# Experts of a four-layer graph network run in two halves of four graphs, in 256-row tiles, with every loop unrolled

**Trace summary.** The page is one execution under the profiler, slowest core; times in us unless marked ns, Lnnn a source line. Parts: engine busy times, 40 slices in busy tenths (PEclk is TensorE's granted clock), DMA queues, the critical chain, the costliest instruction groups (busy, mean ns, idle before and its releaser), DMA issues.

```text
span 976.2 us, 24907 instructions
## 1 busy us (share of the span) xinstructions
PE 831.6 (85%) x7229; PEld 718.3 (74%) x7230; DVE 662.4 (68%) x2342; ACT 525.6 (54%) x1193; POOL 507.0 (52%) x749
## 2 busy tenths in 40 slices
PE   1999999998999960499998048988899899999997
PEld 1777777776778750277776038888899799999997
DVE  7557877775877677287788256777775666666663
ACT  1646776675677740377776001333334666666664
POOL 3324777775877677942222677777760322222220
PEclk9979999998999995699999568989989899999999
DMA  8640423404060014586662136868666200000011
GB/s 355 247 174 1 195 90 139 201 26 192 27 264 31 27 49 129 190 300 218 215 199 114 54 98 196 250 198 252 202 207 195 87 2 28 19 12 33 1 43 45
DMA packets 53761, 129.43 MB, mean 133 GB/s; under 512 B 8791, under 2 KB 34135, under 8 KB 51610
## 3 DMA queue, kind: packets, MB, share of 16 engines
q1 hardware_dynamic: 42346, 101.23, 29.7%
q0 software_dynamic: 11312, 27.02, 8.0%
HBM read 103.05 MB, written 25.17 MB: 131 GB/s over the span
## 4 chain that ended last, share of the span: by engine, by line
PE 60%; POOL 19%; issue 10%; DVE 8%; DMA 1%; SPq 1%; ACT 1%; DVEq 0%; POOLq 0%; ACTq 0%
POOL work L830 12%; PE ps L1088 12%; PE ps L1353 9%; PE ps L691 5%; PE ps L701 5%; PE ps L1375 4%; PE ps L1363 3%; PE ps L1076 3%; PE ps L1098 3%; POOL expert_rows L510 3%; PE ps L1369 3%; PE ps L956 2%; PE ps L683 2%; PE ps L1071 2%; PE ps L1364 1%
## 5 line engine op out<-in xcount | busy, mean ns | idle before, releaser
L956 PE MATMUL ps<-work,adjT 128*128 128x128 f32 x1024 | 132.1, 285 | 39.4 <-DVE work L902 39.4
L956 PEld LDWEIGHTS ps<-work,adjT 128*128 128x128 f32 x1024 | 126.9, 202 | 39.6 <-issue 39.6
L510 POOL DMA_INDIRECT expert_rows<-work x128 | 133.4, 1042 | 36.2 <-issue 31.2
L1353 PE MATMUL ps<-work,adjT 128*128 128x129 f32 x1024 | 133.7, 285 | 20.1 <-DVE work L1221 20.1
L830 POOL DMA_INDIRECT work<-expert_out,work x128 | 127.8, 999 | 44.0 <-issue 37.3
L1353 PEld LDWEIGHTS ps<-work,adjT 128*128 128x128 f32 x1024 | 124.7, 198 | 19.7 <-issue 19.7
L1011 DVE TENSOR_TENSOR work<-adjT,ws 128x512 f32<-128x512 f32 x128 | 88.4, 692 | 62.2 <-PE ps L1088 61.8
L1088 PE MATMUL ps<-work 128*128 128x128 f32 x1024 | 126.9, 278 | 0.0
L1088 PEld LDWEIGHTS ps<-work 128*128 128x128 f32 x1024 | 121.4, 194 | 0.1
L720 ACT ACTIVATE work<-ps,eb 128x512 f32<-128x512 f32 (+1 forms) x156 | 94.4, 689 | 31.6 <-PE ps L691 31.6
L929 ACT COPY work<-ps 128x256 f32<-128x256 f32 x64 | 23.7, 370 | 162.5 <-PE ps L964 162.5
(11 more groups left out here) (195 smaller groups left out, 1790.7 us busy)
## 6 DMA issues: line engine op xcount, KB each, us to landing
adjT<-in_adjT SPq DMA_DIRECT2D x8, 4096.0 KB, 14.0
adjT<-in_adjT SPq DMA_DIRECT2D x64, 512.0 KB
work<-expert_rows SPq DMA_DIRECT2D x39, 256.0 KB, 3.2
expert_out<-work POOLq DMA_DIRECT2D x39, 256.0 KB, 3.9
adjT<-in_wr SPq DMA_DIRECT2D x16, 512.0 KB, 4.2
out<-x SPq DMA_DIRECT2D x4, 1024.0 KB, 3.9
x<-in_x SPq DMA_DIRECT2D x1, 3072.0 KB, 32.0
expert_rows<-work SPq DMA_DIRECT2D x9, 256.0 KB, 2.4
```

Source lines behind the costliest of these rows:

```text
L510: G.indirect_dma_start(xs_rows, bass.IndirectOffsetOnAxis(slot[:, ring, k, i:i + 1], 0), zhl[:, ring, i, :], None).then_inc(r_scat[ring], 16)
L956: mm = M.matmul(ps[:, t.s % 2, 0:D], adjT[:, par, i, m * P:(m + 1) * P], xsC[:, par, m], start=(m == 0), stop=(m == TB - 1))
L1353: mm = M.matmul(ps[:, t.s % 2, 0:D + 1], adjT[:, p, i, m * P:(m + 1) * P], xn[:, p * TB + m, :], start=(m == 0), stop=(m == TB - 1))
```

**Timings so far.**

- time, median of 3 runs: 975.99 us (974.09 to 978.49)
- span of the profiled execution: 976.2 us
- TensorE busy: 831.6 us (85%)
- VectorE busy: 662.4 us (68%)
- ScalarE busy: 525.6 us (54%)
- GpSimd busy: 507.0 us (52%)
- bytes moved: 129.43 MB, mean 133 GB/s

**Task.**

```python
# A: graph layer
neighbor_sum = jnp.einsum('bnm,bmd->bnd', adjacency, x)
h = jnp.einsum('bnd,dh->bnh', epsilon * x + neighbor_sum, W1) + b1      # H = 512
out = jnp.einsum('bnh,hd->bnd', jax.nn.silu(_rmsnorm(h, rms_weight)), W2) + b2
# B: 8 experts, each row goes to the two with the highest logits
logits = jnp.einsum('bsd,de->bse', xn, Wr) + br
top_vals, top_idx = jax.lax.top_k(logits, 2); w = jax.nn.softmax(top_vals, axis=-1)
for e in range(8):
    h = jax.nn.gelu(jnp.einsum('bsd,dh->bsh', xn, W1[e]) + b1[e], approximate=False)   # H = 256
    y = y + (jnp.einsum('bsh,hd->bsd', h, W2[e]) + b2[e]) * w_full[..., e, None]
# C: graph layer with the normalized adjacency
neighbor = jnp.einsum('bij,bjf->bif', eye - s_out * adj * s_in, xn)
x = x + jax.nn.softplus(xn @ W_self + neighbor @ W_neigh)
# D: two hidden layers, with one routed expert of 16 for each block of 128 rows
for l in range(2):
    h = jax.nn.relu(h @ Ws[l].T + bs[l] + h @ Wr[l, route].T + br[l, route] + h)
out = h @ Wo.T + bo
```

**Modification.** The expert stage becomes two phases of four graphs. Each phase has its own region of scattered rows, its own counts, tables and output tensor in DRAM. Tiles have 256 rows instead of 512, so there are 78 of them. Counts, tables and places of phase 0 are built in the middle of stage A, and so are the split weights of the second expert matmul. The buffers of B move from the shared work area into `adjT[:, 0]`, the tables into a tensor of their own. The first 16 steps of B are emitted together with the last steps of A, and the first 16 steps of C (gathers, combine and normalization of the first graphs) together with the last steps of B; GpSimd starts gathering when phase 0 is stored. ScalarE computes each gelu once and copies it to f16, TensorE reads the second weights straight from the table, and SyncE issues the stores. All hardware loops are unrolled into straight code, with constant semaphore values and addresses; the expert number of D is loaded once for each layer.

```diff
-TS = 512
-NT = (2 * B * N + E * (TS - 1)) // TS
-CAP = B * N + TS
+TS = 256
+PH = 2
+TP = T // PH
+NTP = (2 * B * N // PH + E * (TS - 1)) // TS
+NT = PH * NTP
+CAP = B * N // PH + TS
+PHASE_ROWS = E * CAP + TS
 L1, E1 = 2, 16
 LN_EPS = 1e-5
 RMS_EPS = 1e-6
@@ -48,51 +52,43 @@
 UA = 2 * TB
 RT = 4
 RINGS = UA // RT
-UB = 12
-ZIN = 4
+GP = TP // RT
+ZIN = 8
+YO = 4
 UD = 16
 LAG_D = 7
-def at_step(step, total, unroll):
-    return lambda k: Tile(0, step - k, unroll) if 0 <= step - k < total else None
+LAG_B = 3
...
+def lagged(emit, total, lag, begun=0, following=None):
+    for step in range(begun, total + lag):
+        emit(at_step(step, total))
         if following:
             following(step)
...
-        xs_rows = nc.dram_tensor("expert_rows", [E * CAP + TS, 2 * D], F16, kind="Internal").ap()
-        y_rows = nc.dram_tensor("expert_out", [NT * TS, D], F32, kind="Internal").ap()
+        xs_rows = nc.dram_tensor("expert_rows", [PH * PHASE_ROWS, 2 * D], F16, kind="Internal").ap()
+        y_rows = [nc.dram_tensor(f"expert_out{q}", [NTP * TS, D], F32, kind="Internal").ap() for q in range(PH)]
...
+        tables = sb("tables", [P, 1640])
+        at_t = [0]
...
+        def route_end_dve(dve, step):
+            for q in range(PH):
+                at = (q + 1) * TP - RT + R_POS + 1
+                if step == at:
+                    route_counts_dve(dve, q)
+                if step == at + 1:
+                    route_table_dve(dve, q)
+                if step == at + 2:
+                    route_back_dve(dve, q)
+            if step == TP:
+                expert_weights_dve(dve)
+        def route_end_pe(pe, tile):
+            for q in range(PH):
+                if is_tile(tile(R_POS + 1), (q + 1) * TP - RT):
+                    pe.wait_ge(r_chosen, (q + 1) * GP)
+                    pe.wait_ge(r_slot, (q + 1) * GP)
+                    nc.tensor.matmul(cnt, ones[:], chosen[:, q], start=True, stop=True).then_inc(r_cnt, 1)
...
+        bspace = adjT[:, 0].rearrange("p a b -> p (a b)")
+        at_b = [0]
...
         zin = wb([ZIN, TS // P, 2 * D], F16)
         zTb = wb([2, 2, TS], F16)
         hT = wb([2, HB, TS])
-        hhl = wb([3, 2, HB, TS], F16)
-        w2t = wb([2, 2, HB * D], F16)
-        yo = wb([3, TS // P, D])
+        hhl = wb([3, 2, HB * TS], F16)
+        yo = wb([YO, TS // P, D])
+        B_START = T + 11
+        B_BEGUN = T + LAG_A - B_START
+        STORE_LAG = ZIN + 4
+        ADJ_EVERY = 4
+        def begin_b(emit_b):
+            return lambda step: emit_b(at_step(step - B_START, NT)) if step >= B_START else None
         def stage_b_sp(sp):
...
+            for j in range(NT + STORE_LAG):
+                if j < NT:
+                    b, q = j % ZIN, j // NTP
+                    if j == NTP - 4:
+                        route_end_sp(sp, 1)
+                    if j == 0:
+                        sp.wait_ge(s_agg, T - TB)
+                        sp.wait_ge(s_dout, T - TB)
+                    if j % NTP == 0:
+                        sp.wait_ge(r_tab, q + 1)
+                        sp.wait_ge(r_padded[q], PADDED)
+                        for ring in range(RINGS):
+                            sp.wait_ge(r_scat[q][ring], SCATTERED)
+                    at_least(sp, b_tr, j - (ZIN - 1))
+                    row0 = sp.value_load(btable[0:1, j:j + 1], min_val=q * PHASE_ROWS, max_val=q * PHASE_ROWS + E * CAP)
                     sp.dma_start(zin[:, b], xs_rows[bass.ds(row0, TS), :].rearrange("(s p) c -> p s c", p=P)).then_inc(b_load[b], 16)
-                    if is_tile(t, 2):
+                    if j == ZIN:
                         for dst, name in CONST3:
                             sp.dma_start(dst, in_ap[name]).then_inc(s_const3, 16)
-                    if isinstance(t.n, int):
...
+                    i = j // ADJ_EVERY - ZIN // ADJ_EVERY
+                    if j % ADJ_EVERY == 0 and 0 <= i < TB:
+                        if i == 0:
+                            sp.wait_ge(s_agg, T)
+                            sp.wait_ge(s_dout, T)
+                        sp.dma_start(adjT[:, 1, i], in_ap["adjT"][0, :, i]).then_inc(c_adj[1], 16)
+                if j >= STORE_LAG:
+                    t = j - STORE_LAG
+                    sp.wait_ge(b_out, t + 1)
+                    q, k = divmod(t, NTP)
+                    sp.dma_start(y_rows[q][k * TS:(k + 1) * TS, :].rearrange("(s p) c -> p s c", p=P), yo[:, t % YO]).then_inc(b_store[q][t % YO], 16)
...
+        def emit_b_pe(tile):
+            M, pe = nc.tensor, nc.tensor
+            if t := tile(0):
+                b = t.n % ZIN
+                if t.n == 0:
+                    pe.wait_ge(s_aggv, T)
+                pe.wait_ge(b_load[b], 16 * (t.n // ZIN + 1))
+                at_least(pe, b_zt, t.n - 1)
+                tr = ps[:, t.n % 2].bitcast(F16)[:, 0:2 * TS].rearrange("p (h q) -> p h q", h=2)
+                for s in range(TS // P):
+                    for h in range(2):
+                        mm = M.transpose(tr[:, h, s * P:(s + 1) * P], zin[:, b, s, h * D:(h + 1) * D], ident16[:])
+                mm.then_inc(b_tr, 1)
+            if t := tile(1):
+                e = pe.value_load(etab[0:1, t.n:t.n + 1], min_val=0, max_val=E - 1)
+                if t.n == 0:
+                    pe.wait_ge(s_aggc, T)
+                    pe.wait_ge(s_u, T)
+                pe.wait_ge(b_zt, t.n + 1)
+                at_least(pe, b_f32, t.n - 1)
+                for c in range(HB):
+                    for n, (a, w) in enumerate(((0, 0), (0, 1), (1, 0))):
+                        mm = M.matmul(ps[:, 2 + t.n % 2, c * TS:(c + 1) * TS],
+                                      ew1[:, bass.ds(e * 2 + w, 1), c * P:(c + 1) * P].rearrange("p a b -> p (a b)"),
+                                      zTb[:, t.n % 2, a], start=(n == 0), stop=(n == 2))
+                mm.then_inc(b_h, 1)
+            if t := tile(3):
+                e = pe.value_load(etab[0:1, t.n:t.n + 1], min_val=0, max_val=E - 1)
+                if t.n == 0:
+                    pe.wait_ge(s_stc, T)
+                    pe.wait_ge(b_w2, 1)
+                pe.wait_ge(b_lo, t.n + 1)
+                at_least(pe, b_out, t.n - 1)
+                for s in range(TS // P):
                     for c in range(HB):
                         for n, (a, w) in enumerate(((0, 0), (0, 1), (1, 0))):
-                            mm = M.matmul(ps[:, 2 + 2 * (t.s % 2) + c, 0:TS],
...
+                            k = w * HB + c
+                            mm = M.matmul(ps[:, 4 + t.n % 2, s * D:(s + 1) * D], hhl[:, t.n % 3, a, c * TS + s * P:c * TS + (s + 1) * P],
+                                          ew2[:, bass.ds(e, 1), k * D:(k + 1) * D].rearrange("p a b -> p (a b)"),
+                                          start=(c == 0 and n == 0), stop=(c == HB - 1 and n == 2))
+                mm.then_inc(b_y, 1)
...
+        def emit_b_act(tile):
+            S, act = nc.scalar, nc.scalar
+            if t := tile(1):
+                e = act.value_load(etab[0:1, t.n:t.n + 1], min_val=0, max_val=E - 1)
+                act.wait_ge(b_h, t.n + 1)
+                at_least(act, b_lo, t.n - 1)
+                for c in range(HB):
+                    ge = S.activation(hT[:, t.n % 2, c], ps[:, 2 + t.n % 2, c * TS:(c + 1) * TS], ACT.Gelu,
+                                      bias=eb1[:, bass.ds(e * HB + c, 1)], scale=1.0 / WSCALE)
+                ge.then_inc(b_f32, 1)
+                at_least(act, b_y, t.n - 2)
+                act.wait_ge(b_f32, t.n + 1)
+                S.copy(hhl[:, t.n % 3, 0], hT[:, t.n % 2].rearrange("p c q -> p (c q)")).then_inc(b_hi, 1)
+        def emit_b_dve(tile):
+            V, dve = nc.vector, nc.vector
+            if t := tile(0):
+                dve.wait_ge(b_tr, t.n + 1)
+                at_least(dve, b_h, t.n - 1)
+                V.tensor_copy(zTb[:, t.n % 2].rearrange("p h q -> p (h q)"), ps[:, t.n % 2].bitcast(F16)[:, 0:2 * TS]).then_inc(b_zt, 1)
+            if t := tile(2):
+                at_least(dve, b_y, t.n - 2)
+                dve.wait_ge(b_hi, t.n + 1)
+                V.tensor_tensor(hhl[:, t.n % 3, 1], hT[:, t.n % 2].rearrange("p c q -> p (c q)"), hhl[:, t.n % 3, 0], ALU.subtract).then_inc(b_lo, 1)
+            if t := tile(3):
+                e = dve.value_load(etab[0:1, t.n:t.n + 1], min_val=0, max_val=E - 1)
+                dve.wait_ge(b_y, t.n + 1)
+                if t.n >= YO:
+                    free = t.n - YO
+                    dve.wait_ge(b_store[free // NTP][free % YO], 16 * stored(free))
+                V.scalar_tensor_tensor(yo[:, t.n % YO], ps[:, 4 + t.n % 2, 0:TS // P * D].rearrange("p (s d) -> p s d", d=D),
+                                       1.0 / WSCALE, eb2[:, bass.ds(e, 1), :].to_broadcast([P, TS // P, D]),
+                                       ALU.mult, ALU.add).then_inc(b_out, 1)
+        def stored(t):
...
+        C_BEGUN = MAIN
+        C_START = NT + LAG_B - C_BEGUN
```

(42 more changed lines are left out.)

**Forecast.** The two joints of stage B, ahead of and behind it, were taken to bound the kernel where the change acts. Sum: 976 - 52 + 19 + 7 - 40 - 8 + 8 = 910 us, range 886 to 936.

**Outcome.** Run time went up by 2.7%.

The changed kernel takes 1003.99 us (median of 4, 1001.39 to 1005.23) beside 977.24 us for the kernel before on the same chip: a ratio of 1.027, 95% interval 1.0223 to 1.0317. The kernel became slower; 910 us had been forecast.

A forecast was written before the change was run, and what follows sets the result against it.

The forecast's parts named there:

- The idle time ahead of the experts goes: Joint ahead of stage B: phase 0 is prepared inside A, so B starts at about 357 us, a gain of 52.
- The idle time behind the experts goes: Joint between B and C: C finds two graphs already gathered, so 40 us of TensorE's second hole go.
- A 256-row step takes 1.85 us: Stage B: 1.85 us a step instead of 3.2 for 512 rows; 144 us for 78 steps, 19 us back.
- The other side: Stage B: handoffs, expert loads and store waits hold the step near 2.9 us, time near 992 us; slower 0.04.
- The gathers run ahead, and C gets 8 us shorter: Stage C, paced by GpSimd's gathers: they run ahead of the matmuls, so 8 us more go.
- Tables and weights in the middle of A cost 8 us: Stage A: tables and weights made inside it cost VectorE 8 us.
- D stays: Stage D: its time does not change, so it has no term in the sum.

**Why the prediction was wrong.**

The main cause: the time of an expert tile hardly shrank with its rows (3.30 us for 512 rows, 2.86 for 256), because TensorE's own queue pays for each tile, not for each row. There are 78 tiles instead of 39, and each pays for two loads of its expert number instead of one. In the kernel before, 256 rows cost 1.65 us of stage B; after the change they cost 2.86 us, so the stage took 240 us between its first and last matmul instead of 135. The overlap had gained 80 us. With one of the two loads of the expert number taken out of TensorE's queue, and nothing else changed, the kernel took 961.68 us instead of 1003.99 and was 1.9% faster than the kernel before (ratio 0.9815, 0.9788 to 0.9843).

Point by point:

- **The idle time ahead of the experts goes, a gain of 52 us.** Right in kind, too large in size. The first transpose of stage B starts at 359.4 us where 357 was forecast, but the prediction set this against 409, where in the kernel before the first low part (VectorE's low f16 half of a gelu's result) starts. The first transpose starts at 400.4 there, so the gain is 41 us; from low part to low part (408.8 and 368.5) it is 40. The stretch 360 to 370 us, with the routing still draining, holds 6.21 us of matmuls instead of 1.78.
- **The idle time behind the experts goes.** Right. The pause between the last expert matmul and the first adjacency matmul of C fell from 39.7 to 0.7 us; 40 was forecast.
- **A 256-row step takes 1.85 us.** Wrong, and this is the step that failed: it took 2.86 us in the middle of the stage (440 to 520 us). 78 times 1.01 us is 79 us of the 94 us by which the forecast missed; the 11 us in C below and the smaller terms, partly against each other, are the rest. The estimate went from a 3.2 us step to 1.85, half and a little more for the handoffs and the doubled loads, with no row behind that little: it was 0.25 us and measured 1.26. The term splits by measurement. Cutting the tiles of the kernel before to 256 rows took 256 rows from 1.65 to 2.10 us (and the kernel from 979 to 1002 us), with one load for each tile. The change put a second load into the queue, ahead of the second matmul group. Taking it out brings 2.86 down to 2.11 where no store stalls the engines (2.28 with one such stall in the mean), and adding a third brings it up to 3.48. So 0.45 us came from the small tile and 0.75 from the second load. What else the change did to a tile (straight code, second weights read from the table, one gelu) moved the step by nothing in sum: with one load it is 2.11 us, and 2.10 in the kernel before with 256-row tiles. As other waits take over part of what a load leaves, a load was worth less over the whole kernel: 42 us for the second, 35 for the third. With two loads on TensorE the small step was far from what ScalarE (two gelus of 0.47 and a copy of 0.62) or VectorE (0.42, 0.41 and 0.68) need.
- **The other side.** The prediction did name a step near 2.9 us as the strongest way to a slower kernel, and priced it at 992 us, but gave all of "slower" 4%. Its list of causes held the right one, the expert loads, beside two that did not matter much: the handoffs over VectorE were no limit, since with constant expert numbers on TensorE alone the same handoffs ran at 1.92 us a tile, and VectorE waited for stores only 5.1 us in all of B.
- **The gathers run ahead, and C gets 8 us shorter.** Wrong in sign, by 11 us: C took 191.0 us instead of 187.8. The head start was there (gathers from 494.6 us, some 106 us before C), but GpSimd works in order, and after 22 of the first 32 gathers it waited 68.1 us for statistics that VectorE makes late in B. With the two small operations on these statistics moved behind the gathers of graph 1, C took 181.4 us, 6 less than in the kernel before, and the kernel 992.9 (one run, on a chip where the kernel before took 974); with the load taken out as well it took 951.45 on that chip.
- **Tables and weights in the middle of A cost 8 us.** Too much: the last adjacency matmul of A starts at 346.6 us instead of 345.7.
- **D stays.** Right: 212.0 against 213.6 us. Straight code instead of loops moved neither D nor A visibly.

Why a load costs what it does can be read from two sets of rows. From the start of a load to the first matmul behind it there are 0.9 to 1.0 us in each of three kernels. What differs is how much work TensorE still has when the load begins. In a 512-row tile the load begins at 457.1, with 24 matmuls and 8 transposes that last until 458.10, and the group behind it starts before they end: no gap. With 256-row tiles in the kernel before, the load begins at 464.2, the work lasts until 464.98 and the next group starts at 465.19. In the changed kernel the load ahead of the second group has only six short matmuls before it: it begins at 466.2, they end at 466.62, and the group starts at 467.10, 1.33 us after the first one instead of 0.69 without the load. So this load costs its own gap of 0.48 us and the overlap of one group's end with the next one's begin, 0.16 us; the rest of the 0.75 shows as a shorter gap ahead of the first group. Two loads in a row start 0.6 us apart (464.0 and 464.6), which is what the third load added to a step.

The load stands among the rows of TensorE's sequencer, with 0.30 us for the load and 0.15 us for register arithmetic, and matmuls of the group ahead run meanwhile. The Trainium skill, page "Perfetto Trace Analysis", section "Sequencer Loop", says that a sequencer hands engine instructions on to a queue but executes control instructions itself; these rows agree with it. The Trainium skill's page "TensorE: Matmul & The Clock Gate", section "Step-by-step: what each phase is for", says that the end of one matmul normally overlaps the start of the next, and that an isolated one cannot hide its end; the 0.16 us of overlap that comes back without the load agrees in kind (the ends of matmuls are modelled in this profile).

The profile's wait table misleads at this place: it laid 27.2 us of TensorE's idle time in B on VectorE's low parts, and 1.07 us of one tile when a load was added. The second matmul group that started at 467.10 reads a low part that was done at 464.63. The releaser is inferred from semaphore events, and a register load has none. With the load gone and VectorE's work unchanged, that wait fell from 27.2 to 4.6 us.

What stays open: how the 0.45 us that the small tile alone costs splits by cause (for 256 rows TensorE's idle time grew from 0.05 to 0.30 us and its busy time from 1.60 to 1.80); why the queue reaches a load only 0.4 us before six matmuls end and 1.0 us before 24 and 8 end; and what holds the step at 1.92 us with no loads (from 460 to 500 us it is 1.76, with TensorE busy 36.8 of 40 us).

**What to carry to other kernels.**

Before cutting tiles in half, list what each engine's queue holds once for each tile, register loads and address arithmetic on TensorE first, and ask whether the work queued ahead of each still covers it; price it in a step of the present kernel, by the time from the load's own rows to the next matmul. Keep a loaded register for all stages of a pipelined tile that use it. When stages are merged, follow every in-order queue through the joint: one wait for a late result behind which useful transfers stand gives the head start back.

**What the runs showed of the hardware that was not expected.**

- A load of one number from SBUF into a TensorE register, with only six matmuls of 256 columns ahead of it, lengthened each undisturbed step by 0.75 us (second load) and 0.62 us (third), though its own row shows 0.30 us.
- Such a load is not counted as busy time, and the wait table puts its time on "issue" or on the last engine that signalled; only the rows of its own line (TENSOR_LOAD, FUSED_REGOPS) show it.
- The high busy share of TensorE (87% after, 85% before) did not show the loss: from 440 to 520 us its busy share was 73% (58.74 of 80 us), and even that held groups that overlap little: 2.10 us of busy time for 256 rows (58.74 us for 28 tiles), where the kernel before has 1.60 (77.71 us for 24.2 tiles of 512 rows, halved).
